# Decoder stack on one core: first-pair weights in two loads, the value preparation moved, fold items re-placed, one residual moved

### Which function is being tuned?

```python
x = norm(x + causal_attention(x, 16 heads of 64))    # softmax over the query axis
x = norm(x + cross_attention(x, ctx, null key, 16 heads))
x = norm(x + quantised_ffn(x))
x = norm(x + causal_attention(x, 1 head of 256))
x = norm(x + cross_attention(x, ctx, 8 heads))       # ctx is 2 x 77 x 192
x = norm(x + x @ (W + up_aux @ lora_up @ lora_down @ down_aux).T + b)
```

### What does the change do?

Four things change. The load of the first pair's weights (query, key and value, 384 KB) becomes two: the query third ahead of the two first parts of `xt`, the other two thirds behind them. In unit 0, `values` goes right behind `down`, in the other bank, and `up` stays behind the first projection. In the last block the fold's items 4 and 5 move from the second unit to the third, and from item 4 on (not 10) the items go round five banks; an item in one of the three banks that are added waits until all scores of the block are masked. At the end, VectorE adds the residual of tile 14 ahead of the norm of tile 13.

```diff
-    IN_UNIT = (2, 6, 10)
+    IN_UNIT = (2, 4, 10)
+    IN_TURNS = IN_UNIT[1]
...
     def place(self, n):
-        if n < self.IN_BLOCK:
+        if n < self.IN_TURNS:
             return n % 2
         if n < self.N_VW:
-            return (n - self.IN_BLOCK) % 5
+            return (n - self.IN_TURNS) % 5
...
-        self.loads = [self.pair_load(0)] + x_parts + [(self.bqk[:], src["a0_bqk"], self.bqk_in)]
+        first_q = (self.w[:, 0, 0:1], src["a0_w"][0][:, 0:1], self.w_first)
+        first_kv = (self.w[:, 0, 1:3], src["a0_w"][0][:, 1:3], self.w_in[0])
+        self.loads = [first_q] + x_parts[0:2] + [first_kv, x_parts[2]] + [(self.bqk[:], src["a0_bqk"], self.bqk_in)]
...
             def project_first(at, part):
                 if at == 0:
-                    pe.wait_ge(given.w_in[0], 16)
+                    pe.wait_ge(given.w_first, 16)
                     pe.wait_ge(given.x_in[0], 16)
...
                 else:
                     half = part % 2
+                    pe.wait_ge(given.w_in[0], 16)
...
                 if i == 0:
                     ready.down(pe, spare[0])
+                    ready.values(pe, spare[1])
...
                         if i == 0 and part == 0:
-                            ready.up(pe, spare[1])
-                            ready.values(pe, spare[0])
+                            ready.up(pe, spare[0])
...
                 if i == 0:
-                    ready.take_up(nc, dve, spare[1])
-                    ready.take_values(nc, dve, spare[0], keep)
+                    ready.take_values(nc, dve, spare[1], keep)
+                    ready.take_up(nc, dve, spare[0])
...
+                    if n == NT - 1:
+                        dve.wait_ge(normed[YN], n - 1)
...
             last(norm, 15, XN)
+            last(residual, 14, YN)
             last(norm, 13, YN)
-            last(residual, 14, YN)
             last(norm, 14, YN)
```

More of the change, by code:

```diff
@@ L391, in __init__ @@
         self.keep_in = t.sem("p_keep_in")
-        self.less_s, self.made, self.taken = t.sem("p_less"), t.sem("p_made"), t.sem("p_taken")
+        self.made, self.taken = t.sem("p_made"), t.sem("p_taken")
         small = ((self.qkv_t[:], src["qkv1_t"]), (self.wo_a[:], src["wo_a"]),
@@ L408, in up @@
     def up(self, pe, bank):
-        pe.wait_ge(self.taken, 1)
+        pe.wait_ge(self.taken, 2)
         pe.matmul(bank[0:self.LU, 0:D], self.up_t[:], self.l1[:], start=True, stop=True).then_inc(self.made, 1)
     def product(self, pe, bank, which, by):
-        pe.wait_ge(self.less_s, 1)
+        pe.wait_ge(self.taken, 1)
         for i in range(DC):
@@ L423, in forward @@
     def forward(self, pe, bank):
-        pe.wait_ge(self.taken, 2)
+        pe.wait_ge(self.taken, 4)
         for i in range(DC):
@@ L429, in queries @@
     def queries(self, pe, bank):
-        pe.wait_ge(self.taken, 3)
+        pe.wait_ge(self.taken, 4)
         self.product(pe, bank, 0, self.qkv_t[:, 1])
@@ L435, in less_last @@
         nc.vector.tensor_tensor(self.qkv_t[:, :, :, 1:D], self.qkv_t[:, :, :, 1:D],
-                                self.qkv_t[:, :, :, D:D + 1].broadcast_to([P, 3, DC, D - 1]), ALU.subtract).then_inc(self.less_s, 1)
+                                self.qkv_t[:, :, :, D:D + 1].broadcast_to([P, 3, DC, D - 1]), ALU.subtract).then_inc(self.taken, 1)
     def take_down(self, nc, dve, bank):
@@ L442, in take_up @@
     def take_up(self, nc, dve, bank):
-        dve.wait_ge(self.made, 2)
+        dve.wait_ge(self.made, 3)
         nc.vector.tensor_copy(self.l2[:], bank[0:self.LU, 0:D]).then_inc(self.taken, 1)
     def take_values(self, nc, dve, bank, keep):
-        dve.wait_ge(self.made, 3)
+        dve.wait_ge(self.made, 2)
         nc.vector.tensor_copy(keep.wvo[:], bank.rearrange("p (i n) -> p i n", i=DC)).then_inc(self.taken, 1)
@@ L523, in __init__ @@
         self.w_in = [t.sem("a0_w_in_%d" % i) for i in range(2)]
+        self.w_first = t.sem("a0_w_first")
         self.src = src
@@ L718, in weigh @@
                 if i == 0:
-                    pe.wait_ge(ready.taken, 5)
+                    pe.wait_ge(ready.taken, 6)
                 if p == 0 and m > 0:
```

### Where does the old version spend its time?

How to read it: one execution, slowest core, us unless ns; L and a number is a source line. 1 busy time by engine, 2 the same in 40 slices (tenths; PEclk the granted TensorE clock), 3 DMA queues, 4 the chain that set the end, 5 groups by cost and what they waited for, 6 DMA issues and landing times.

```text
span 955.0 us, 17221 instructions
## 1 busy us (share of the span) xinstructions
PE 937.8 (98%) x6370; PEld 598.0 (63%) x6370; DVE 597.6 (63%) x1715; ACT 532.0 (56%) x1337; POOL 213.2 (22%) x376
## 2 busy tenths in 40 slices
PE   8999999999999999999999999999999899999996
PEld 4544455545444444565777778777776576878885
DVE  2556555576555555555448888888887534567776
ACT  3555665665566556654546666766665432345552
POOL 0030000000000000020224343343432211146665
PEclk9999999999999999999999999999999999999999
DMA  9310101001013100002401102111001321011100
GB/s 314 153 40 23 39 24 33 14 23 40 23 40 89 40 23 23 24 12 68 136 1 56 56 1 78 56 43 36 1 22 45 96 75 44 29 39 34 45 23 34
DMA packets 25896, 47.66 MB, mean 50 GB/s; under 512 B 2366, under 2 KB 16725, under 8 KB 24917
## 3 DMA queue, kind: packets, MB, share of 16 engines
q1 hardware_dynamic: 25812, 46.56, 14.7%
HBM read 31.87 MB, written 14.68 MB: 49 GB/s over the span
## 4 chain that ended last, share of the span: by engine, by line
PE 92%; DVE 4%; ACT 1%; POOL 1%; issue 1%; POOLq 0%; DVEq 0%
PE a_ps_s L660 17%; PE a_ps_o L729 13%; PE a_ps_s L710 13%; PE t_ps_c L1450 7%; PE t_ps_w L1430 6%; PE t_ps_a L246 5%; PE t_ps_s L2042 4%; PE t_ps_o L2061 3%; PE a_ps_o L1018 3%; PE a_ps_s L996 3%; PE t_ps_w L1438 2%; PE t_ps_f L2080 1%; PE t_ps_x L1509 1%; PE t_ps_c L1491 1%; PE t_ps_h L1473 1%; PE t_ps_s L2050 1%
## 5 line engine op out<-in xcount | busy, mean ns | idle before, releaser
L801 ACT ACTIVATE a_probs<-a_probs,a_negmax 128x1024 f32<-128x1024 f32 (+7 forms) x256 | 195.0, 763 | 126.3 <-DVE a_negmax L854 126.3
L854 DVE CUSTOM_DVE_ANT_0 a_probs<-a_ps_s,a_hide 128x1024 f32<-128x1024 f32 (+4 forms) x160 | 126.5, 821 | 93.0 <-PE a_ps_s L710 93.0
L729 PE MATMUL a_ps_o<-a_probs,a_v_s 128*64 128x512 f32 (+3 forms) x768 | 134.4, 492 | 0.0
L710 PE MATMUL a_ps_s<-a_q_t,a_k_t 64*64 64x512 f32 (+7 forms) x1536 | 128.1, 471 | 0.0
L660 PE MATMUL a_ps_s<-a_xt,a_w 128*64 128x512 f32 (+1 forms) x520 | 115.6, 586 | 1.5 <-DVE a_negmax L854 1.5
L710 PEld LDWEIGHTS a_ps_s<-a_q_t,a_k_t 64*64 64x64 f32 x1536 | 65.2, 133 | 60.9 <-issue 54.2
L729 PEld LDWEIGHTS a_ps_o<-a_probs,a_v_s 128*64 128x64 f32 x768 | 49.8, 136 | 78.0 <-issue 71.4
L660 PEld LDWEIGHTS a_ps_s<-a_xt,a_w 128*64 128x64 f32 x520 | 36.7, 137 | 65.4 <-issue 60.5
L1430 PE MATMUL t_ps_w<-k_wk,t_nt 128*128 128x390 f32 (+1 forms) x192 | 70.5, 517 | 0.1
L1597 ACT ACTIVATE t_pr<-t_ps_w,t_mx 128x78 f32<-128x78 f32 x256 | 60.1, 335 | 15.5 <-DVE t_mx L1714 15.2
L1450 PE MATMUL t_ps_c<-k_vw,t_pt 128*128 128x256 f32 x300 | 67.3, 379 | 0.0
(11 more groups left out here) (223 smaller groups left out, 1567.9 us busy)
## 6 DMA issues: line engine op xcount, KB each, us to landing
d_heads<-a_out SPq DMA_DIRECT2D x16, 512.0 KB, 2.8
t_heads<-d_heads SPq DMA_DIRECT2D x8, 1024.0 KB, 5.4
a_w<-in_a_w SPq DMA_DIRECT2D x8, 384.0 KB, 4.0
x_wkv<-in_w_t SPq DMA_DIRECT2D x2, 1024.0 KB, 11.7
t_xb<-in_x SPq DMA_DIRECT2D x8, 256.0 KB, 5.7
d_x<-t_x SPq DMA_DIRECT2D x4, 512.0 KB, 6.5
a_xb<-d_x SPq DMA_DIRECT2D x2, 1024.0 KB, 8.5
d_x<-a_x SPq DMA_DIRECT2D x16, 128.0 KB, 1.7
```

The lines of the kernel that those rows point to most:

```text
L710: mm = pe.matmul(ps_s[c * DH:(c + 1) * DH, h, at:at + hi - lo], k_t[rows, m % 2, keys:keys + DH], q_t[rows, m % 2, lo:hi], start=True, sto ...
L729: mm = pe.matmul(ps_o[rows, lo:hi], v_s[:, i % 2, k, rows], probs[:, i % 2, h, at:at + hi - lo], start=j == 0, stop=last)
L801: nc.scalar.activation(probs[:, i % 2, h, lo:lo + n], probs[:, i % 2, h, lo:lo + n], ACT.Exp, bias=negmax[:, m % 2, j, h:h + 1], scale=-1. ...
L854: nc.vector.tensor_tensor_reduce(to, held, hidden, -1.0, 3.4e38, ALU.add, ALU.min, negmax[:, m % 2, j, h:h + 1]).then_inc(maxed, 1)
```

### How fast was the old version?

| what | before |
|---|---|
| median of 3 runs | 957.55 us (956.83 to 957.56) |
| profiled execution, its own time | 956.78 us |
| its span | 955.0 us |
| PE busy | 937.8 us (98%) |
| DVE busy | 597.6 us (63%) |
| ACT busy | 532.0 us (56%) |
| chain that ended last, PE | 92% |
| chain that ended last, DVE | 4% |
| PE waits for POOL `a_hide` at the start | 1.6 us, 1 time |
| longest PE wait for DVE `t_r` | 1.5 us |
| longest PE wait for DVE `a_negmax` in L660 | 1.5 us |
| PE waits for ACT `k_wk` and DVE `x_kbd` in L309 | 0.7 and 0.5 us |

### What happened to the run time?

The kernel needs nearly the same time, 0.48% less.

| what | before | after |
|---|---|---|
| median, 6 runs each | 957.42 us (956.83 to 957.56) | 952.39 us (951.73 to 952.76) |
| ratio of the runs | | 0.9952, 95% interval 0.9942 to 0.9962 |
| profiled execution, its own time | 956.78 us | 952.36 us |
| its span | 955.0 us | 950.6 us |
| PE busy | 937.8 us (98%) | 936.5 us (99%) |

The change wins 5.03 us by the medians, where 3.84 us were forecast. The medians leave the size of the gain open by some tenths, as executions of the kernel before lie partly at 956.1 to 957.0 us and partly near 957.5, for a cause that is not shown, and its median in later runs was 956.82 us (25 runs) and 956.66 us (13 runs). Gone from the list of TensorE's waits after the change are the 1.5 us for the masks in the first block, the 0.7 and 0.5 us in the last block of the first self-attention, and the 1.5 us for the residual at the end.

A forecast was written before the change was run, and what follows sets the result against it. TensorE, busy 98% of the span, was taken to bound the kernel; idle time removed, 1.46 + 1.28 + 1.1 = 3.84 us, was to take 957.55 to 953.7 us, range 952.6 to 955.2.

The forecast's parts named there:

- The direction: Whole kernel: faster by over 0.2% at 0.87, within 0.2% at 0.11, slower by over 0.2% at 0.02.
- all three places: TensorE's idle time filled or removed at the start, in the last block and at the end.
- the three terms: Forecast gains: 1.46 us at the start, 1.28 us in the last block, about 1.1 us at the end.
- the fold's term: Last block: item 4's 0.53 us wait and item 9's 0.75 us wait both go, 1.28 us.
- a wait of items 6 to 8 for all masks: Last block: the new wait for all masks should be over when items 4 and 5 are through.
- The start: First block: the 1.99 us value product fills TensorE's idle time before the first masked scores, winning the whole 1.46 us.
- The end: Residual of tile 14 starts earlier, ahead of tile 13's norm; the chain through it moves by about 1.1 us.
- The two loads: Start: splitting the load wins nothing, as the first projection begins only when the warm-up matmuls are through.
- The strongest way to slower: Second projection: late key and value weights stall TensorE 4 us or more, giving about 958 us.

### Why was the prediction nearly right, and one term of it too small?

The change was forecast to win 3.84 us (953.7, range 952.6 to 955.2). It won 5.03 us by the medians (957.42 to 952.39), 0.2 us beyond the range's lower end, and 4.92 us in the traces from the first scores to the last norm, a distance that does not depend on the start. The direction and all three places were right; one of the three terms was too small.

**The main cause** is idle time of TensorE that went, and the largest piece is in the last block of the first self-attention, 2.28 us: with the fold's items 4 and 5 a unit later, five banks from item 4 on and nothing else changed, the kernel took 954.72 us against 956.82, and the distance from the first scores to the last norm shrank by 2.30 us. The value product moved alone shrank it by 1.54 us, the last residual moved alone by 1.01 us; the three add up to the whole.

**The step that failed** is the fold's term, "both waits go: 1.28 us". Two waits were counted, 0.53 us of item 4 and 0.75 us of item 9, because the matmul rows name these two. There was a third: item 8 waited for VectorE's copy of item 6, which shows only at the weight load (0.55 us listed), whereas the matmul view merges items 6 to 8 into one row without a wait. Leaving items 4 and 5 where they were and adding only the banks gave 1.34 us for items 8 and 9 (3.54 us became 2.20), and the rest, 0.80 us, was item 4's. The two named waits were too small as well, each by 0.27 us (0.80 for 0.53, 1.02 for 0.75), and item 8's came to 0.32. Of the 0.27 us, 0.17 are because a matmul row is listed as ending that much after the next one can start (3.42 us listed, 3.25 to the next row), and 0.10 because the first pass behind a pause takes so much longer than the 0.26 us of the others. What was new in the change, a wait of items 6 to 8 for all masks, cost nothing: the twelve passes of items 4 to 9 ran without a break. A further 0.13 us came ahead of the output weights, where a bank had waited 0.27 us for ScalarE. Forecast 1.28, measured 2.14 + 0.13.

**The start** was forecast as the whole idle time of 1.46 us, although the value product is longer (1.99 us) than the gap. That held: the first block became 1.53 us shorter, in the whole change and with the value product moved alone (the 0.07 us more is the same overlap of rows: the product ahead of the gap is listed with 0.59 us, and now the next row starts 0.52 us behind its start); the projection behind the product began 0.39 us later after the first scores (5.08 us behind them, before 4.69), and no wait appeared.

**The end** was forecast at 1.1 us by moving the residual of tile 14 from behind a norm. Measured 1.10 us, and 1.09 between the same two norms when moved alone (1.01 over the whole distance from the first scores to the last norm). The norm of tile 13 that now stands between residual and next norm (944.53 to 944.91) fits while GpSimd works on the deviation (`t_rstd`, until 945.6) and costs nothing.

**The two loads** were forecast to win nothing, as the first projection starts when the warm-up matmuls are through. With one load again the kernel took 951.85 us, 5.0 us below before, as with two; the time alone would allow 1 us either way, but the distance from the first scores to the last norm is 930.48 us with one load and 930.45 with two. With two loads and a warm-up matmul fewer the first projection started at 5.34 us instead of 7.01, so it had not waited for data.

**The strongest way to slower** was a stall of 4 us at the second projection, for key and value weights that land late. In the trace of the whole change they landed at 7.6 us (issued at 2.56, 5.0 us to landing), and the projection that needs them is the second, some 1.7 us of matmuls behind the first one's start at 7.01, so at about 8.7: it did not stall.

**What the two single traces mislead about:** the profiled execution after started its first scores 0.51 us later than the one before. In seven executions with three warm-up matmuls this start follows the moment of the full clock, at half its shift (entry at 5.59: scores at 16.87; at 6.91: 17.53; at 7.25: 17.65), whichever way the weights are loaded. The latest (7.25) shifts them by a little less, 0.12 us for 0.34. The profiled execution of before had an early full clock (5.89 us), that of after a later one (6.91); hence 4.42 us between the times of the two profiled executions (956.78 and 952.36), where the distances from the first scores on give 4.92. That the medians give as much as 5.03 may in part be chance: of the six executions of before four lie at 957.35 to 957.56, of 25 later ones only eight above 957.1.

### What carries over to other kernels?

Count a stall on TensorE from distances between fixed instructions at the same work, not from the idle time that merged matmul rows name: here 1.28 us of named waits were 2.14 us. The weight loads' rows tell where a wait is (three here, not two), but not its size: they listed 2.82 us. Work that is in the queue anyhow fills a gap for its full length even where it is longer than the gap, provided that nothing waits for what comes behind it. And small gains are measured from the first instruction behind the warm-up, since a start that varies by half a microsecond between executions is as large as the effect.

### What was not expected of the hardware?

Until the rise of the clock the warm-up matmuls ran at half pace: a pass of 512 columns took 0.85 us, and a 128x128 weight load 0.34 us, where the same load takes 0.19 us in the last block. Two of the warm-up's weight loads and the first of the projection, in the timeline of the kernel before:

```profile
2.65 0.34 PEld L735 LDWEIGHTS a_ps_s<-a_hide 128*128 128x128 f32 x1 [0.52 <-issue]
3.50 0.34 PEld L735 LDWEIGHTS a_ps_s<-a_hide 128*128 128x128 f32 x1 [0.52 <-issue]
...
6.50 0.63 PEld L660 LDWEIGHTS a_ps_s<-a_xt,a_w 128*64 128x64 f32 x8 [0.95 <-issue]
```

The profile's clock column reads 1.00 for this stretch; the pace of the rows says 1.2 GHz, half of the 2.4 that the rest runs at (a pass of 312 columns takes 0.26 us there, which would be 0.43 us for 512), and the record's first entry only marks the rise. Before its rise the engine had worked from 1.63 us on without a pause, and yet the rise came anywhere from 5.59 to 7.44 us. What a late rise costs here is about half of the delay. The Trainium skill ("TensorE: Matmul & The Clock Gate", section "What's actually happening") says that the throttled state is the default and that activity releases it, at 1.2 and 2.4 GHz; the half pace of the first passes agrees.

Taking one warm-up matmul away therefore moved the first projection by 1.67 us but the first scores by only 0.65 us (17.53 to 16.88, with a rise at 6.91 and at 7.44 us), and no gain over the whole change shows in the time (951.66 against 956.66 before, interval of the gain 4.0 to 6.8 us): the projection then ran its first matmuls at the lower level (1.2 GHz). Whether such a kernel is faster than the one with three stays open at this noise.
